# Aggregation tiles of a graph layer taken in two column halves on one Trainium2 core

## The chip, the cores and the metric

The kernel runs on one core of one Trainium2 chip. Its time is the device time of one execution in microseconds. The kernel before was run three times: 1660.79 us is the median, 1660.56 the lowest, 1660.93 the highest. A further execution was taken by the hardware profiler; every row of the profile shown here is from that one.

## The reference

Inputs: x is 8 x 2048 x 512 (fp32), adj is 2048 x 2048 of 0 and 1 (int32), W is 512 x 1024, b has 512 entries.

```
Wi, Wj = W[:, :512], W[:, 512:]
mi = x @ Wi.T                      # per batch, 2048 x 512
mj = x @ Wj.T
a = adj as float; deg = a.sum(axis=1)
g = deg[None, :, None] * (mi + b) + einsum('ij,bjo->bio', a, mj)
out = layernorm(x + g)             # over the last axis, eps 1e-5, no scale or shift
```

## The kernel before, in words

The work goes batch by batch (8 of them). A batch has 16 row tiles of 128 rows.

In the projection phase each row tile of x (already transposed, 128 x 512) is multiplied with both halves of W. For precision x and W are split into a high part, a low part and a difference: 4 matmuls of the differences go to `cross_ps` (L295), 8 of high and low parts to `main_ps` (L305, L307), all 128x128 weights against 128x512 moving columns in fp32r. ScalarE copies cross_ps out, VectorE combines (L502 for mj, L510 for mi). mj stays on chip as `mj_hi` and `mj_lo`, for all 2048 rows of the batch. mi goes to DRAM. POOL makes the difference part `x_df` (L247) from what ScalarE's `parts` has written (x_hi, x_lo).

In the aggregation phase each of the 16 output tiles is a sum over 16 blocks of adj, once with mj_hi and once with mj_lo: 32 matmuls of 512 columns into one PSUM bank, `agg_ps0` or `agg_ps1` in turn (L329). The adj block for a tile is widened to fp32r by ScalarE in one copy of 128x2048 (L411, `widen`), two tiles ahead, after the tile that used the same buffer has finished. A tile starts when adjT is there and when VectorE has summed the tile before last (`sum_ready`). VectorE does, in program order, the `residual` of the next tile (L538: mi times deg plus x), then `normalise` of this one: sum with PSUM (L544), statistics (L546), aggregate (L548), add eps (L550), root on ScalarE (L415), reciprocal and one Newton step (L553 to L561), and the final scaling (L563). SyncE stores the tile.

Batch 0 carries extra work: adj is loaded in 64 chunks, cast to int8 on ScalarE and counted into `deg_part` by VectorE (L521, L524, `count_chunk`); four times (`degrees`, L314) TensorE sums 512 counts over the partitions by 4 matmuls with a 2-column vector of ones into `deg_ps`, and VectorE copies these out (L529). Batch 0 is unrolled, batches 1 to 6 are a loop with inner loops over groups of tiles (the aggregation's inner loop on TensorE does two tiles a turn, 7 turns), batch 7 has inner loops of its own.

Nothing but program order on each engine and the semaphores sets the order; there is no scheduler. The 8 PSUM banks are used by main_ps (2), cross_ps (2), agg_ps (2) and deg_ps (1).

Of the kernel before, what the change touches and what calls it, by code (L numbers as in the profile page):

```python
# [5 lines left out]
def bass_adj_resnorm(nc, x, xt, adjt, wt, b, out):  # L6
    fp32 = mybir.dt.float32
# [5 lines left out]
    ALU = mybir.AluOpType  # L13
# [4 lines left out]
    DO = wt.shape[2]  # L18
    P = 128
    NT = N // P  # L20
# [6 lines left out]
    NP = NT // 2  # L27
    TILES = NB * NT
    WARM_UP = 48
    LN = 7  # L30
    EPS = 1e-5
    HI_BITS = 0xFFFFF000
    S = 4096.0
# [5 lines left out]
    with ctx:  # L39
        def sb(name, shape, dt):  # L40
            return ctx.enter_context(nc.sbuf_tensor(name, shape, dt))

        def pb(name):
            return ctx.enter_context(nc.psum_tensor(name, [P, 512], fp32))

        def sem(name):
            return ctx.enter_context(nc.semaphore(name))
# [23 lines left out]
        deg = sb("deg", [P, NT], fp32)  # L71
        ones = sb("ones", [P, 2], fp32)
        warm = sb("warm", [P, P], bf16)
        stats = sb("stats", [P, 6], fp32)
        mean_var = sb("mean_var", [P, 2], fp32)
        var_eps = sb("var_eps", [P, 1], fp32)
        std = sb("std", [P, 1], fp32)
# [3 lines left out]

        main_ps = [pb(f"main_ps{h}") for h in range(2)]
        cross_ps = [pb(f"cross_ps{h}") for h in range(2)]
        agg_ps = [pb(f"agg_ps{s}") for s in range(2)]
        deg_ps = pb("deg_ps")

        w_stage = [r[0], r[1], r[2], r[3], mi_in[0], mi_in[1], deg_part, mi]
        w_top = [mj, cross[1]]
# [28 lines left out]
        zeroed = sem("zeroed")  # L117
        mib_ready = sem("mib_ready")
        res_ready = sem("res_ready")
        agg_done = sem("agg_done")  # L120
        sum_ready = sem("sum_ready")
        ln_step = sem("ln_step")
        std_ready = sem("std_ready")
# [158 lines left out]
        @block.tensor  # L282
        def _(pe):
            def project(n, s, h, first):
                half = 1 - h
                if first and h == 0:
                    pe.wait_ge(w_ready, DK)
                if first and h == 1:
                    pe.wait_ge(w_ready, 2 * DK)
                if h == 0:  # L290
                    pe.wait_ge(x_df_ready, n + 1)
                if not first:
                    pe.wait_ge(cross_ready, 2 * n - 1 + h)
                for k in range(DK):
                    last = nc.tensor.matmul(cross_ps[h][:, :], x_df[s][:, k * P:(k + 1) * P],  # L295
                                            W_df[:, half * DK + k, :], start=(k == 0), stop=(k == DK - 1))
                last.then_inc(cross_done, 1)
                if first and h == 0:
                    pe.wait_ge(w_hi_ready, DK)
                if first and h == 1:  # L300
                    pe.wait_ge(w_hi_ready, 2 * DK)
                if not first:
                    pe.wait_ge(mj_ready if h == 0 else mi_ready, n)
                for k in range(DK):
                    nc.tensor.matmul(main_ps[h][:, :], x_hi[s][:, k * P:(k + 1) * P],  # L305
                                     W_hi[:, half * DK + k, :], start=(k == 0), stop=False)
                    last = nc.tensor.matmul(main_ps[h][:, :], x_lo[s][:, k * P:(k + 1) * P],  # L307
                                            W_lo[:, half * DK + k, :], start=False, stop=(k == DK - 1))
                last.then_inc(main_done, 1)

            def degrees(q):
                pe.wait_ge(deg_part_ready, NT * (q + 1))
                for t in range(TPB):
                    last = nc.tensor.matmul(deg_ps[:, 2 * t:2 * t + 2], deg_part[:, t * P:(t + 1) * P], ones[:, :],  # L314
                                            start=True, stop=True)
                last.then_inc(deg_in_psum, 1)

            def aggregate(bt, i, s, first, wait_free):
                m = NT * bt + i
                if wait_free:  # L320
                    pe.wait_ge(sum_ready, m - 1)
                pe.wait_ge(adjT_ready, m + 1)
                if first:
                    pe.wait_ge(mj_lo_ready, NT * bt + NT - 1)
                for j in range(NT):
                    if first and j == NT - 1:
                        pe.wait_ge(mj_lo_ready, NT * bt + NT)
                    for part in (mj_hi, mj_lo):
                        last = nc.tensor.matmul(agg_ps[s][:, :], adjT[s][:, j, :], part[:, j, :],  # L329
                                                start=(j == 0 and part is mj_hi),  # L330
                                                stop=(j == NT - 1 and part is mj_lo))
                last.then_inc(agg_done, 1)

            def batch(bt):
                zero = known(bt) and bt == 0
                final = known(bt) and bt == NB - 1

                def proj(g):
                    for u in range(GT):
                        n = NT * bt + GT * g + u  # L340
                        for h in range(2):
                            project(n, u % 2, h, zero and known(g) and g == 0 and u == 0)
                            if zero and g == 2 and u == 0 and h == 0:
                                degrees(0)

                over_groups(pe, zero, False, proj)

                if zero:
                    for i in range(NT):
                        if i == 1:  # L350
                            degrees(1)
                        if i == 7:
                            degrees(2)
                        if i == 11:
                            degrees(3)
                        aggregate(0, i, i % 2, i == 0, i >= 2)
                else:
                    for i in range(2):
                        aggregate(bt, i, i, i == 0, True)
                    with pe.Fori(1, NP) as k:  # L360
                        for i in range(2):
                            aggregate(bt, 2 * k + i, i, False, True)

            pe.wait_ge(zeroed, 2)
            with pe.Fori(0, WARM_UP // 4) as _:
                for _ in range(4):
                    nc.tensor.matmul(agg_ps[0][:, 0:P], warm[:, :], warm[:, :], start=True, stop=True)
            over_batches(pe, batch)

        @block.scalar  # L370
        def _(act):
# [39 lines left out]
                nc.scalar.activation(adjT[s][:, :, :], adjT8[:, :, bass.ds(i * P, P)], ACT.Copy).then_inc(adjT_ready, 1)  # L411

            def root(m):
                act.wait_ge(ln_step, LN * m + 3)
                nc.scalar.activation(std[:, :], var_eps[:, :], ACT.Sqrt).then_inc(std_ready, 1)  # L415

            for order in range(DK):
# [51 lines left out]
        def _(dve):  # L469
# [57 lines left out]
            def take_degrees(q):  # L527
                dve.wait_ge(deg_in_psum, q + 1)
                nc.vector.tensor_copy(deg[:, q * TPB:(q + 1) * TPB],  # L529
                                      deg_ps[:, 0:2 * TPB].rearrange("p (t c) -> p t c", c=2)[:, :, 0]  # L530
                                      ).then_inc(deg_ready, 1)

            def residual(m, i, u, turn):
# [6 lines left out]

            def normalise(m, u, s):
                dve.wait_ge(res_ready, m + 1)
                dve.wait_ge(agg_done, m + 1)
                nc.vector.tensor_tensor(r[u][:, :], agg_ps[s][:, :], r[u][:, :], ALU.add).then_inc(sum_ready, 1)  # L544
                dve.drain()
                nc.vector.bn_stats(stats[:, :], r[u][:, :]).then_inc(ln_step, 1)  # L546
                dve.drain()
                nc.vector.bn_aggr(mean_var[:, :], stats[:, :]).then_inc(ln_step, 1)  # L548
                dve.wait_ge(ln_step, LN * m + 2)
                nc.vector.tensor_scalar_add(var_eps[:, :], mean_var[:, 1:2], EPS).then_inc(ln_step, 1)  # L550

                dve.wait_ge(std_ready, m + 1)
                nc.vector.reciprocal(inv0[:, :], std[:, :]).then_inc(ln_step, 1)  # L553
                dve.wait_ge(ln_step, LN * m + 4)
                nc.vector.scalar_tensor_tensor(newton[:, 0:1], inv0[:, :], var_eps[:, :], inv0[:, :],
                                               ALU.mult, ALU.mult).then_inc(ln_step, 1)
                dve.wait_ge(ln_step, LN * m + 5)
                nc.vector.tensor_scalar(newton[:, 1:2], newton[:, 0:1], -0.5, 1.5,
                                        ALU.mult, ALU.add).then_inc(ln_step, 1)
                dve.wait_ge(ln_step, LN * m + 6)  # L560
                nc.vector.tensor_tensor(inv_std[:, :], inv0[:, :], newton[:, 1:2], ALU.mult).then_inc(ln_step, 1)  # L561
                dve.wait_ge(ln_step, LN * m + 7)
                nc.vector.tensor_scalar(r[u][:, :], r[u][:, :], mean_var[:, 0:1], inv_std[:, :],  # L563
                                        ALU.subtract, ALU.mult).then_inc(norm_ready, 1)

# [89 lines left out]
```

## Time and profile before

| | |
|---|---|
| median of the runs | 1660.79 us |
| profiled execution | 1659.85 us |
| its span, first to last instruction | 1658.0 us |
| TensorE busy | 1639.1 us, 99% |
| VectorE, ScalarE, POOL busy | 851.4, 665.0, 504.9 us |
| share of the chain by L329 | 56% |
| mean granted TensorE clock | 0.996 |

The chain of waits is followed back from the last instruction; its pieces tile the span, so their shares are time that was on the path. The granted clock is a share of 2.4 GHz. The ends of matmuls are modelled and matmuls overlap, so distances between starts are to be read, not the durations.

### The profile page before, as it was taken

The numbers are of one execution on the slowest core, as the hardware profiler recorded it, in microseconds if no ns is written. First come the engines' busy times: TensorE is split into PE (matmuls) and PEld (weight loads), VectorE is DVE, ScalarE is ACT, GpSimd is POOL, SyncE is SP. The second block draws the span as 40 slices with busy tenths as digits, with TensorE's granted clock in tenths as the row PEclk, the third lists the DMA queues.
The fourth block names the chain that finished last, engine by engine and source line by source line (L and its number), as shares of the span: only waits on it lengthen the run. The fifth ranks groups of instructions, "written<-read, shape, count | busy, mean of one in ns | idle before, by whom it ended". The sixth has DMA issues, their size and how long they took to land.

```text
span 1658.0 us, 24935 instructions
## 1 busy us (share of the span) xinstructions
PE 1639.1 (99%) x7248; PEld 1354.8 (82%) x7248; DVE 851.4 (51%) x1884; ACT 665.0 (40%) x970; POOL 504.9 (30%) x390
## 2 busy tenths in 40 slices
PE   7999999999999999999999999999999999999998
PEld 5888888888888888888888888888888888888886
DVE  7768754455444544444544554444454445444544
ACT  5665435423344323442345332453225533255221
POOL 2542124311343113431134311443114421144210
PEclk8999999999999999999999999999999999999999
DMA  5656522333224332333322432224322343232432
GB/s 172 190 185 221 187 81 89 126 115 101 81 97 126 108 108 76 101 127 108 98 85 94 128 106 95 90 93 133 109 87 89 101 129 105 82 102 82 127 114 70
DMA packets 102698, 187.26 MB, mean 113 GB/s; under 512 B 11408, under 2 KB 11408, under 8 KB 102672
## 3 DMA queue, kind: packets, MB, share of 16 engines
q1 hardware_dynamic: 84528, 153.92, 29.0%
q10 hardware_dynamic: 18144, 33.04, 6.5%
q8 instruction: 11, 0.18, 0.0%
q14 instruction: 15, 0.12, 0.0%
HBM read 119.80 MB, written 67.11 MB: 113 GB/s over the span
## 4 chain that ended last, share of the span: by engine, by line
PE 96%; DVE 1%; DMA 1%; issue 1%; ACT 0%; SPq 0%; POOL 0%; DVEq 0%; ACTq 0%
PE agg_ps L329 56%; PE main_ps L305 13%; PE main_ps L307 13%; PE cross_ps L295 13%; DMA mi_dram<-mi 1%; DVE W_lo L479 0%; DVE deg_part L524 0%; PE deg_ps L314 0%; DMA mi_in<-in_wt 0%; ACT x_lo L382 0%; DVE mj L476 0%; DVE cross L476 0%; DVE mi L510 0%; DVE deg_part L521 0%; DVE x_raw L492 0%
## 5 line engine op out<-in xcount | busy, mean ns | idle before, releaser
L329 PE MATMUL agg_ps<-mj_lo,adjT 128*128 128x512 f32 x2048 | 797.9, 390 | 0.0
L329 PE MATMUL agg_ps<-mj_hi,adjT 128*128 128x512 f32 x2048 | 797.8, 390 | 0.0
L411 ACT ACTIVATE adjT<-adjT 128x2048 fp32r (+1 forms) x128 | 245.3, 1917 | 552.1 <-PE agg_ps L329 552.1
L329 PEld LDWEIGHTS agg_ps<-mj_hi,adjT 128*128 128x128 f32 x2048 | 384.4, 188 | 79.9
L329 PEld LDWEIGHTS agg_ps<-mj_lo,adjT 128*128 128x128 f32 x2048 | 384.8, 188 | 79.3
L305 PE MATMUL main_ps<-W_hi,x_hi 128*128 128x512 f32 x1024 | 400.0, 391 | 1.4 <-DVE mi L510 1.4
L307 PE MATMUL main_ps<-W_lo,x_lo 128*128 128x512 f32 x1024 | 399.7, 390 | 0.0
L258 POOL TENSOR_TENSOR mi_in<-mi_in,bias 128x512 f32<-128x512 f32 x128 | 166.0, 1300 | 651.3 <-DMA mi_in<-mi_dram 651.3
L295 PE MATMUL cross_ps<-W_df,x_df 128*128 128x512 f32 x1024 | 275.8, 392 | 9.6 <-POOL x_df L247 8.2
L252 POOL TENSOR_TENSOR mj_lo<-mj,mj_hi 128x512 f32 (+1 forms) x128 | 172.4, 1347 | 277.6 <-ACT mj_hi L399 277.6
L544 DVE TENSOR_TENSOR r<-agg_ps,r 128x512 f32<-128x512 f32 x128 | 88.4, 691 | 316.7 <-PE agg_ps L329 316.6
L395 ACT ACTIVATE cross<-cross_ps 128x512 f32<-128x512 f32 x256 | 150.6, 588 | 214.5 <-PE cross_ps L295 210.3
L295 PEld LDWEIGHTS cross_ps<-W_df,x_df 128*128 128x128 f32 x1024 | 192.0, 188 | 52.4 <-issue 8.3
L247 POOL TENSOR_TENSOR x_df<-x_top,x_lo 128x512 fp32r<-128x512 f32 x128 | 166.3, 1299 | 203.9 <-ACT x_lo L382 203.6
L305 PEld LDWEIGHTS main_ps<-W_hi,x_hi 128*128 128x128 f32 x1024 | 192.7, 188 | 42.5 <-DVE mi L510 2.3
L307 PEld LDWEIGHTS main_ps<-W_lo,x_lo 128*128 128x128 f32 x1024 | 193.0, 188 | 40.0
L502 DVE SCALAR_TENSOR_TENSOR mj<-main_ps,cross 128x512 f32<-128x512 f32 x128 | 88.3, 690 | 206.2 <-PE main_ps L307 199.2
L510 DVE SCALAR_TENSOR_TENSOR mi<-main_ps,cross 128x512 f32<-128x512 f32 x128 | 88.5, 691 | 129.4 <-PE main_ps L307 109.1
L538 DVE SCALAR_TENSOR_TENSOR r<-mi_in,deg,r 128x512 f32<-128x512 f32 x128 | 96.5, 756 | 53.8 <-DMA r<-in_x 43.1
L380 ACT ACTIVATE x_hi<-x_top 128x512 fp32r<-128x512 f32 x128 | 80.8, 631 | 65.5 <-PE main_ps L307 63.8
L546 DVE BATCH_NORM_STATS2 stats<-r 128x6 f32<-128x512 f32 x128 | 88.9, 695 | 11.6
L492 DVE TENSOR_TENSOR x_raw<-x_raw,x_top 128x512 f32<-128x512 f32 x128 | 88.7, 693 | 4.4
(43 smaller groups left out, 586.5 us busy)
## 6 DMA issues: line engine op xcount, KB each, us to landing
mi_dram<-mi SPq DMA_DIRECT2D x128, 256.0 KB, 2.0
mi_in<-mi_dram SPq DMA_DIRECT2D x128, 256.0 KB, 2.7
r<-in_x SPq DMA_DIRECT2D x128, 256.0 KB, 2.7
out<-r SPq DMA_DIRECT2D x128, 256.0 KB, 2.0
x_raw<-in_xt ACTq DMA_DIRECT2D x126, 256.0 KB, 2.7
adj_in<-in_adjt SPq DMA_DIRECT2D x64, 256.0 KB, 3.1
r<-in_wt SPq DMA_DIRECT2D x4, 256.0 KB, 5.3
x_raw<-in_xt SPq DMA_DIRECT2D x2, 256.0 KB, 3.8
```

The costliest lines, as they stand in the source:

```text
L247: pool.tensor_tensor(x_df[s][:, :], x_top[:, :], x_lo[s][:, :].bitcast(fp32), ALU.subtract).then_inc(x_df_ready, 1)
L252: pool.tensor_tensor(mj_lo[:, bass.ds(t, 1), :].rearrange("p t d -> p (t d)"), mj[:, :], mj_hi[:, bass.ds(t, 1), :].rearrange("p t d -> p ...
L258: pool.tensor_tensor(mi_in[u % 2][:, :], mi_in[u % 2][:, :], bias[:, :], ALU.add).then_inc(mib_ready, 1)
L295: last = nc.tensor.matmul(cross_ps[h][:, :], x_df[s][:, k * P:(k + 1) * P], W_df[:, half * DK + k, :], start=(k == 0), stop=(k == DK - 1))
L305: nc.tensor.matmul(main_ps[h][:, :], x_hi[s][:, k * P:(k + 1) * P], W_hi[:, half * DK + k, :], start=(k == 0), stop=False)
L307: last = nc.tensor.matmul(main_ps[h][:, :], x_lo[s][:, k * P:(k + 1) * P], W_lo[:, half * DK + k, :], start=False, stop=(k == DK - 1))
L329: last = nc.tensor.matmul(agg_ps[s][:, :], adjT[s][:, j, :], part[:, j, :], start=(j == 0 and part is mj_hi), stop=(j == NT - 1 and part i ...
L395: nc.scalar.activation(cross[h][:, :], cross_ps[h][:, :], ACT.Copy).then_inc(cross_ready, 1)
L411: nc.scalar.activation(adjT[s][:, :, :], adjT8[:, :, bass.ds(i * P, P)], ACT.Copy).then_inc(adjT_ready, 1)
L492: nc.vector.tensor_tensor(x_raw[s][:, :], x_raw[s][:, :], x_top[:, :], ALU.subtract).then_inc(x_rest_ready, 1)
L538: nc.vector.scalar_tensor_tensor(r[u][:, :], mi_in[u % 2][:, :], deg[:, bass.ds(i, 1)], r[u][:, :], ALU.mult, ALU.add).then_inc(res_ready, 1)
L546: nc.vector.bn_stats(stats[:, :], r[u][:, :]).then_inc(ln_step, 1)
```

## The change

Each aggregation tile is computed in two halves of 256 columns, each in a PSUM bank of its own: all 32 matmuls of columns 0 to 255 first, then all 32 of columns 256 to 511. A new semaphore `agg_half_done` is raised between them. VectorE sums the first half and takes its statistics, then waits for `agg_done` and does the same for the second; the aggregate (bn_aggr) now merges two groups of statistics. One of two drains goes, and two semaphore waits stand in its place. The statistics count one more step, so LN is 8. The two extra banks take the place of deg_ps: the degree sums go to `agg_ps[1][1]` the first time and to `main_ps[0]` the other three, with waits for mj_ready and for the copy of the last degrees; before the aggregation of batch 0 TensorE waits for the first of these copies.

```diff
-        agg_ps = [pb(f"agg_ps{s}") for s in range(2)]
-        deg_ps = pb("deg_ps")
+        agg_ps = [[pb(f"agg_ps{s}{q}") for q in range(2)] for s in range(2)]
+        deg_ps = [agg_ps[1][1], main_ps[0], main_ps[0], main_ps[0]]
...
             def degrees(q):
                 pe.wait_ge(deg_part_ready, NT * (q + 1))
+                if q:
+                    pe.wait_ge(mj_ready, NT)
+                    pe.wait_ge(deg_ready, q)
...
-                for j in range(NT):
-                    if first and j == NT - 1:
-                        pe.wait_ge(mj_lo_ready, NT * bt + NT)
-                    for part in (mj_hi, mj_lo):
-                        last = nc.tensor.matmul(agg_ps[s][:, :], adjT[s][:, j, :], part[:, j, :],
-                                                start=(j == 0 and part is mj_hi),
-                                                stop=(j == NT - 1 and part is mj_lo))
+                for half in range(2):
+                    cols = slice(DH * half, DH * (half + 1))
+                    for j in range(NT):
+                        if first and half == 0 and j == NT - 1:
+                            pe.wait_ge(mj_lo_ready, NT * bt + NT)
+                        for part in (mj_hi, mj_lo):
+                            last = nc.tensor.matmul(agg_ps[s][half][:, 0:DH], adjT[s][:, j, :], part[:, j, cols],
+                                                    start=(j == 0 and part is mj_hi),
+                                                    stop=(j == NT - 1 and part is mj_lo))
+                    if half == 0:
+                        last.then_inc(agg_half_done, 1)
                 last.then_inc(agg_done, 1)
...
                 if zero:
+                    pe.wait_ge(deg_ready, 1)
...
             def normalise(m, u, s):
                 dve.wait_ge(res_ready, m + 1)
+                dve.wait_ge(agg_half_done, m + 1)
+                nc.vector.tensor_tensor(r[u][:, 0:DH], agg_ps[s][0][:, 0:DH], r[u][:, 0:DH],
+                                        ALU.add).then_inc(half_sum_ready, 1)
+                dve.wait_ge(half_sum_ready, m + 1)
+                nc.vector.bn_stats(stats[:, 0, :], r[u][:, 0:DH]).then_inc(ln_step, 1)
                 dve.wait_ge(agg_done, m + 1)
-                nc.vector.tensor_tensor(r[u][:, :], agg_ps[s][:, :], r[u][:, :], ALU.add).then_inc(sum_ready, 1)
+                nc.vector.tensor_tensor(r[u][:, DH:DO], agg_ps[s][1][:, 0:DH], r[u][:, DH:DO],
+                                        ALU.add).then_inc(sum_ready, 1)
+                dve.wait_ge(sum_ready, m + 1)
+                nc.vector.bn_stats(stats[:, 1, :], r[u][:, DH:DO]).then_inc(ln_step, 1)
                 dve.drain()
-                nc.vector.bn_stats(stats[:, :], r[u][:, :]).then_inc(ln_step, 1)
-                dve.drain()
-                nc.vector.bn_aggr(mean_var[:, :], stats[:, :]).then_inc(ln_step, 1)
+                nc.vector.bn_aggr(mean_var[:, :], stats[:, :, :]).then_inc(ln_step, 1)
```

TensorE, in the middle of the first aggregation tile of a batch in the loop, before (agg_ps0 and adjT0 are the bank and the block buffer of the even tiles):

```order
L329 MATMUL agg_ps0<-mj_lo,adjT0 128x512
L327 REGISTER_ALU
L329 MATMUL agg_ps0<-mj_hi,adjT0 128x512
L329 MATMUL agg_ps0<-mj_lo,adjT0 128x512
L322 REGISTER_ALU
L329 MATMUL agg_ps1<-mj_hi,adjT1 128x512
```

and now (agg_ps00 and agg_ps01 are the two halves' banks of the same tile):

```order
L337 MATMUL agg_ps00<-mj_lo,adjT0 128x256
L335 REGISTER_ALU
L337 MATMUL agg_ps00<-mj_hi,adjT0 128x256
L337 MATMUL agg_ps00<-mj_lo,adjT0 128x256
L337 MATMUL agg_ps01<-mj_hi,adjT0 128x256
L337 MATMUL agg_ps01<-mj_lo,adjT0 128x256
```

Where the next tile used to begin after 32 matmuls, the second half of the same tile begins, with the same adjT0; the next tile follows after 64.

VectorE, one tile in the last group of batch 7, before (r0 is the tile's row buffer):

```order
L538 SCALAR_TENSOR_TENSOR r1<-mi_in1,deg,r1 128x512 [waits r_loaded1,mib_ready]
L544 TENSOR_TENSOR r0<-agg_ps0,r0 128x512 [waits agg_done,res_ready]
L546 BN_STATS stats<-r0 128x6
L548 BN_AGGR mean_var<-stats 128x2
L550 TENSOR_SCALAR var_eps<-mean_var 128x1 [waits ln_step]
```

and now:

```order
L549 SCALAR_TENSOR_TENSOR r1<-mi_in1,deg,r1 128x512 [waits r_loaded1,mib_ready]
L555 TENSOR_TENSOR r0<-agg_ps00,r0 128x256 [waits agg_half_done,res_ready]
L558 BN_STATS stats<-r0 128x6 [waits half_sum_ready]
L560 TENSOR_TENSOR r0<-agg_ps01,r0 128x256 [waits agg_done]
L563 BN_STATS stats<-r0 128x6 [waits sum_ready]
L565 BN_AGGR mean_var<-stats 128x2
L567 TENSOR_SCALAR var_eps<-mean_var 128x1 [waits ln_step]
```

One sum and one statistics have become two of each, the first pair behind the new semaphore, the second behind agg_done. All else of the tile stands as it did.

## Rows read from the trace of the kernel before

**Rows 1.** The page: busy us and share by engine; the chain by line

```profile
PE 1639.1 (99%) x7248; PEld 1354.8 (82%) x7248; DVE 851.4 (51%) x1884; ACT 665.0 (40%) x970; POOL 504.9 (30%) x390
...
PE agg_ps L329 56%; PE main_ps L305 13%; PE main_ps L307 13%; PE cross_ps L295 13%; DMA mi_dram<-mi 1%; DVE W_lo L479 0%; DVE deg_part L524 0%; PE deg_ps L314 0%; DMA mi_in<-in_wt 0%; ACT x_lo L382 0%; DVE mj L476 0%; DVE cross L476 0%; DVE mi L510 0%; DVE deg_part L521 0%; DVE x_raw L492 0%
```

**Rows 2.** The page's groups: out<-in, count | busy us, mean ns | idle before, releaser

```profile
L329 PE MATMUL agg_ps<-mj_lo,adjT 128*128 128x512 f32 x2048 | 797.9, 390 | 0.0
...
L411 ACT ACTIVATE adjT<-adjT 128x2048 fp32r (+1 forms) x128 | 245.3, 1917 | 552.1 <-PE agg_ps L329 552.1
...
L544 DVE TENSOR_TENSOR r<-agg_ps,r 128x512 f32<-128x512 f32 x128 | 88.4, 691 | 316.7 <-PE agg_ps L329 316.6
```

**Rows 3.** The chain in order of time, batch 1's end: start us, us, what

```profile
315.55 116.05 PE agg_ps L329 x512
431.60 0.91 PE cross_ps L295 x4
...
437.07 1.19 PE cross_ps L295 x4
```

**Rows 4.** Stretches: length, busy us (count) of PE, PEld, DVE, ACT, POOL; PEclk

```profile
9.00:19.00 10.00, 4.75 (x11) 3.82 (x12) 9.66 (x16) 4.19 (x7) 1.26 (x1) 0.50 0.52 190
...
320.00:430.00 110.00, 110.00 (x487) 91.17 (x486) 56.45 (x151) 29.91 (x29) 20.68 (x16) 1.00 0.35 108
```

**Rows 5.** Timeline of TensorE's matmuls at the low clock: start us, us

```profile
16.53 0.63 PE L307 MATMUL main_ps<-W_lo,x_lo 128*128 128x512 f32 x1
...
18.66 0.63 PE L305 MATMUL main_ps<-W_hi,x_hi 128*128 128x512 f32 x1
```

**Rows 6.** Timeline of weight loads at the first degree product

```profile
66.81 0.97 PEld L314 LDWEIGHTS deg_ps<-ones,deg_part 128*128 128x128 f32 x8 [0.93 <-DVE deg_part L524]
67.69 0.77 PEld L295 LDWEIGHTS cross_ps<-W_df,x_df 128*128 128x128 f32 x4
```

**Rows 7.** Timeline of weight loads, then matmuls, behind the third degree product

```profile
161.90 0.19 PEld L329 LDWEIGHTS agg_ps<-mj_hi,adjT 128*128 128x128 f32 x1
162.01 0.19 PEld L329 LDWEIGHTS agg_ps<-mj_lo,adjT 128*128 128x128 f32 x1
...
161.92 0.49 PE L329 MATMUL agg_ps<-mj_hi,adjT 128*128 128x512 f32 x1
162.25 0.40 PE L329 MATMUL agg_ps<-mj_lo,adjT 128*128 128x512 f32 x1
```

**Rows 8.** VectorE's groups, each form apart

```profile
L546 DVE BATCH_NORM_STATS2 stats<-r 128x6 f32<-128x512 f32 x128 | 88.9, 695 | 11.6
...
L561 DVE TENSOR_TENSOR inv_std<-inv,newton 128x1 f32<-128x1 f32 x128 | 20.4, 159 | 4.7 <-DVE newton L558 0.3
```

**Rows 9.** Timeline of VectorE in batch 0, tiles 9 and 10

```profile
184.10 0.69 DVE L544 TENSOR_TENSOR r<-agg_ps,r 128x512 f32<-128x512 f32 x1
...
190.60 0.75 DVE L538 SCALAR_TENSOR_TENSOR r<-mi_in,deg,r 128x512 f32<-128x512 f32 x1
191.35 0.69 DVE L544 TENSOR_TENSOR r<-agg_ps,r 128x512 f32<-128x512 f32 x1
```

**Rows 10.** Timeline of VectorE, then ScalarE, in a tile of batch 1

```profile
366.43 0.69 DVE L544 TENSOR_TENSOR r<-agg_ps,r 128x512 f32<-128x512 f32 x1 [3.00 <-PE agg_ps L329]
...
366.46 1.92 ACT L411 ACTIVATE adjT<-adjT 128x2048 fp32r x1 [5.11 <-PE agg_ps L329]
368.40 0.20 ACT L415 ACTIVATE std<-var_eps 128x1 f32<-128x1 f32 x1
```

**Rows 11.** Timeline of POOL at the start of batch 2

```profile
435.64 1.29 POOL L247 TENSOR_TENSOR x_df<-x_top,x_lo 128x512 fp32r<-128x512 f32 x1 [17.44 <-ACT x_lo L382]
```

**Rows 12.** Timeline of the end

```profile
1651.42 0.39 PE L329 MATMUL agg_ps<-mj_lo,adjT 128*128 128x512 f32 x1
1651.92 0.69 DVE L544 TENSOR_TENSOR r<-agg_ps,r 128x512 f32<-128x512 f32 x1 [3.66 <-PE agg_ps L329]
```

**Rows 13.** Timeline of TensorE at the last degree product

```profile
191.08 0.95 PE L314 MATMUL deg_ps<-ones,deg_part 128*128 128x2 f32 x8
```

## What the change was predicted to do

> **What bounds the kernel now.** I read the page's busy shares and chain first. TensorE is busy for 99% of the span, the chain by line gives 95% of the span to TensorE's first four lines, 56% to the aggregation L329 alone [rows 1]; VectorE at 51% and ScalarE at 40% are not close. The costliest groups say the same from the other side: the sum L544 and the copy L411 stand idle for hundreds of microseconds because they wait for TensorE, and L329 has no idle time before it (its mj_hi half reads like the mj_lo half shown) [rows 2]. So the waits that this change goes at (VectorE waiting for a tile) cost nothing as they stand, and what counts is how many matmuls TensorE starts and how far apart.
>
> A matmul's "mean ns of one" (390) is not its price, since matmuls overlap. The price is the distance between starts, which the chain of waits gives best: 512 matmuls of 512 columns in one piece of 116.05 us [rows 3], 226.66 ns each, over 16 tiles, with every change of PSUM bank, every wait at a tile's head and seven turns of the loop inside. 128 tiles of 32 are 4096 x 226.66 = 928.4 us, and 928.4 / 1658.0 = 56%, as the page has it.
>
> Where do 226.66 ns come from? In this stretch the granted clock is 1.00, which is the 2.4 GHz level [rows 4], and 512 columns at one per cycle are 213.3 ns. 13.3 ns are left over. At the low level (granted 0.50, 1.2 GHz [rows 4]) five matmuls of the same size lie 2.13 us apart, 426 ns each [rows 5]: 512 columns at 1.2 GHz are 426.7, and nothing is left over. So beside the streaming there is something that does not slow with the array's clock and shows only at the high level.
>
> Each matmul also has a weight load of its own. Where the matmuls have only 2 columns, eight loads pass in 67.69 - 66.81 = 0.88 us [rows 6], 110 ns each, and two loads with nothing between them start at 161.90 and 162.01, again 110 ns [rows 7]. Where the first load is exposed, the next matmul starts at 162.25, 0.33 us after 161.92 [rows 7]: about 110 plus 213. In the steady stream it is 226.66, so a load does hide behind the stream before it, all but at most the 13.3 ns.
>
> **The change part by part.** *TensorE, added.* The 32 matmuls of 512 columns of a tile become 64 of 256, with 64 weight loads: the second half takes the same sixteen adjT blocks again. Columns streamed are the same, matmuls and loads double (4096 more of each). The trace holds no 256-column matmul, so I bound it. A stream of 256 columns is 106.7 ns. From below, the load alone can be the limit: 110 ns, a pair 220, 6.7 less than one matmul now: 4096 x -6.7 = -27 us. From above, nothing overlaps: 110 + 106.7 = 216.7, a pair 433, +207 each, +847 us. Between them the nearest row is the steady stream [rows 3]. If its 13.3 ns are paid once per matmul, one of 256 columns takes 106.7 + 13.3 = 120.0 ns; the load of 110 fits under that, barely. A pair costs 240.0, 13.3 more than now, and 4096 x 13.34 = +54.6 us. I take this value: a surplus that vanishes when the array is slower looks like a fixed stage per instruction, in parallel with the array, and the load hides in the stream already.
>
> [...]
>
> *TensorE, moved.* The four degree products keep their 16 matmuls and go to other banks. They wait in addition for mj_ready and deg_ready; the copy of the first degrees is before the aggregation in the program and the others lie several tiles before the next product. Behind such a wait stands the whole aggregation, but I cost it at 0. The bank changes in mid-tile cost 0 too, as the 16 at tile heads in the 116.05 us do. The loop's body grows from 64 to 128 matmuls; its 7 turns in each of 7 batches cost nothing now. If instruction fetch began to show, the nearest row is the stall after a batch's start (a cross product of 1.19 us where others take 0.91 [rows 3]), 0.3 us: 49 x 0.3 = 15 us at most, in the range only.
>
> *VectorE, added.* Per tile one sum and one statistics of 512 columns become two of 256. A tensor_tensor takes 691 ns at 512 columns and 159 at one [rows 8], so 256 should take 159 + 532/2 = 425; the statistics, 695 at 512, by the same slope 428. That is 850 - 691 = +0.16 and +0.16 us a tile, and one drain fewer. In a tile of batches 1 to 7 VectorE idles 3.00 us before its sum [rows 10], so this is hidden. Its waits come earlier: while VectorE stands at agg_half_done the second half's sum is behind it, which cannot start anyway, and the residual of the next tile is ahead of it. The exposed case is batch 0, where four counts stand in a tile: sums start at 184.10 and 191.35, 7.25 us apart, and VectorE has no idle between (three such tiles stand in a row) [rows 9]. Per tile it becomes 7.25 + 0.32 + 0.08 (one more start) = 7.65, and TensorE's tile becomes 64 x 0.120 = 7.68. Still hidden, just: cost 0. With TensorE at its old 7.25 it would lose 0.4 us in each of three tiles against the 0.5 us that the last count (it ends at 190.60) now has before the degree product that starts at 191.08 [rows 13], and the price would be some 0.7 us once.
>
> *VectorE, removed.* After the last matmul of a tile only half a sum and half the statistics remain: (691 - 425) + (695 - 428) = 0.53 us earlier. In the steady tiles nobody waits for it: ScalarE widens the next block until 368.38 and takes the root at 368.40 [rows 10], so half of this is lost already there, and TensorE needs this tile's bank only a tile later. At a batch's start TensorE's stall comes from x_df, which POOL starts at 435.64 after ScalarE's parts [rows 11], and these wait for TensorE's own first products: no gain. It counts once, at the very end, where the sum follows the last matmul and the statistics, the root, the scaling and the store follow the sum, with nothing beside them [rows 12]: -0.5 us.
>
> **The sum.** The profiled execution took 1659.85 us (span 1658.0 and 1.85 around it). 1659.85 + 54.6 - 0.5 = 1713.95. The median of the runs shown is 1660.79, 0.9 above the profiled one, so for a median I say 1714.5.
>
> **Rivals.**
> *A, my forecast: a fixed 13.3 ns per matmul.* 1714.5. With 1 ns either way on the 120 (8192 x 1 = 8 us), its own range is 1706 to 1724. Chance 0.60.
> *B, the surplus is a share of the columns (a moving read a little slower than the array).* Then 256 columns cost half of 226.66, 113.3 ns, still above the load's 110, and a pair costs what one costs now. For it: it too vanishes at 1.2 GHz, and no row of another width speaks against it. Against it: nothing but the form of the surplus. The span moves by -0.5 for the tail and +0.7 for batch 0: 1661, the same. This is the rival on the other side, and it holds from the point where 256-column matmuls start 113.3 ns apart or less. Chance 0.08; 0.02 more for a surplus of a few ns, between B and A.
> *C, the load sets the rhythm, at 110 ns.* 8192 x 0.110 = 901, -27 and batch 0's VectorE gives some of it back: 1636. For it: the 2-column rows. Against it: the surplus of 13.3 would have to go away. Chance 0.04.
> *D, load and surplus add up*, since the load now fills the whole stream: 110 + 13.3 = 123.3, up to 125. 8192 x 0.125 = 1024, +95.6: 1756. For it: the load is no longer 100 ns shorter than the stream but 3 ns longer, so whatever hid in that slack is exposed. Chance 0.20, with 1724 to 1758 all counted here.
> *E, loads and streams in series.* 216.7 ns each, +847: about 2507. Against it: 226.66 in the steady stream where the exposed case shows 0.33 us. A fall to 1.2 GHz would end in the same place (2 x 213 ns a pair), and nothing in rows 4 suggests it, TensorE being busy throughout. Chance 0.06.
> [...]
>
> **How the numbers follow.** A and D hold 0.80, and 1700 to 1758 takes both in; outside are B, C and what lies between B and A (0.14) below and E (0.06) above. A difference under 0.2% (3.3 us) can't be told from none here. Faster is C and a bit of B: 0.05. Same is most of B: 0.07. Slower is A, D, E and what lies between B and A: 0.88.
>
> **What the changed profile would show.** The piece of 512 matmuls in the chain becomes 1024 in 122.9 us (120.0 each) under A, 116.05 under B, 112.6 under C, 128 under D. The gaps between batches stay. VectorE's busy time grows by 128 x 0.32 = 41 us to about 892, with none of it in the chain; L329's place holds 59% or so of the span. After the last matmul VectorE's first instruction should be the second half's sum of about 0.43 us. I am wrong if the mean start distance of a 256-column matmul is outside 118.7 to 121.3 ns, or if the aggregation shows idle TensorE between matmuls.

## The result and the profile after

The changed kernel takes 1712.54 us (median of 4 runs, 1712.21 to 1713.08) against 1660.67 us for the one before (4 runs). The ratio is 1.0314 with a 95% interval of 1.0298 to 1.0329: 3.1% slower, 51.9 us. Its profiled execution took 1712.42 us with a span of 1710.6 us. Forecast were 1714.5 us, 1706 to 1724 for the likeliest case and 1700 to 1758 in all.

The page of the changed kernel, busy shares and chain by line, against [rows 1]:

```profile
PE 1691.5 (99%) x11344; PEld 1568.6 (92%) x11344; DVE 882.4 (52%) x2140; ACT 653.2 (38%) x970; POOL 505.1 (30%) x390
...
PE agg_ps L337 57%; PE main_ps L308 13%; PE main_ps L310 13%; PE cross_ps L298 12%; DMA mi_dram<-mi 2%; DVE deg_part L535 0%; DVE W_lo L490 0%; DMA mi_in<-in_wt 0%; SPq L167 0%; PE main_ps L320 0%; DVE mj L487 0%; DVE cross L487 0%; DVE deg_part L532 0%; DVE x_raw L503 0%; POOL x_df L250 0%
```

11344 matmuls instead of 7248 are the 4096 more that the change adds. TensorE is as full as before, and "99% busy" says nothing of the 52 us more that the same arithmetic takes. What moved is the weight loads: 82% to 92% of the span.

The granted clock in the aggregation is 1.00 as before (the last number but two; the columns are those of [rows 4]):

```profile
330.00:440.00 110.00, 110.00 (x919) 110.00 (x918) 58.63 (x179) 28.38 (x29) 18.16 (x14) 1.00 0.32 98
```

The groups of the changed kernel by line and form, against [rows 2] and [rows 8]; the columns are as there:

```profile
L337 PE MATMUL agg_ps<-mj_hi,adjT 128*128 128x256 f32 x4096 | 983.7, 283 | 0.0
L337 PEld LDWEIGHTS agg_ps<-mj_lo,adjT 128*128 128x128 f32 x4096 | 786.4, 192 | 0.3
...
L563 DVE BATCH_NORM_STATS2 stats<-r 128x6 f32<-128x256 f32 x128 | 54.8, 428 | 4.4
L560 DVE TENSOR_TENSOR r<-agg_ps,r 128x256 f32<-128x256 f32 x128 | 54.1, 423 | 286.1 <-PE agg_ps L337 286.1
L555 DVE TENSOR_TENSOR r<-agg_ps,r 128x256 f32<-128x256 f32 x128 | 53.5, 418 | 7.2 <-PE agg_ps L337 7.2
```

and the same group of weight loads in the kernel before:

```profile
L329 PEld LDWEIGHTS agg_ps<-mj_lo,adjT 128*128 128x128 f32 x2048 | 384.8, 188 | 79.3
```

The forecast durations of the halves, 425 and 428 ns, are 423 (418 for the first half) and 428. The group of the aggregation's weight loads for mj_lo had 79.3 us of idle before its loads in total, and now has 0.3: one load follows the other without a gap.

The chain of the changed kernel in order of time at the end of batch 1 and the start of batch 2, against [rows 3]:

```profile
322.52 122.87 PE agg_ps L337 x1024
445.39 0.93 PE cross_ps L298 x4
...
450.86 0.91 PE cross_ps L298 x4
...
532.46 122.87 PE agg_ps L337 x1024
```

122.87 us for 1024 matmuls are 119.99 ns each; 120.0 was forecast. From 256 to 512 columns the distance grows by 226.66 - 119.99 = 106.67 ns, 0.4167 ns a column or 2.4 columns per ns at a granted clock of 1.00. That rate is the "2.4" of the prediction and of what follows; 119.99 - 256 / 2.4 = 13.3 ns are left over. The stall of 0.3 us that stood on the cross product at 437.07 is gone (0.91 at 450.86), and that was not forecast. A batch is now 532.46 - 322.52 = 209.94 us from aggregation to aggregation.

The end of the changed kernel, against [rows 12]:

```profile
1704.75 0.28 PE L337 MATMUL agg_ps<-mj_lo,adjT 128*128 128x256 f32 x1
1705.07 0.42 DVE L560 TENSOR_TENSOR r<-agg_ps,r 128x256 f32<-128x256 f32 x1 [2.88 <-PE agg_ps L337]
...
1708.12 0.33 SPq L228 DMA_DIRECT2D out<-r  x1
```

and the store of the kernel before, which belongs behind them:

```profile
1655.54 0.33 SPq L225 DMA_DIRECT2D out<-r  x1
```

The store is issued 3.05 us after the last sum starts; before it was 1655.54 - 1651.92 = 3.62 us. That is 0.57 us earlier, forecast 0.53.

### The profile page after: what moved, and what is told of

It reads as the page before. It is cut to its first block, busy times and chain, and to the rows that moved or that the text cites. A ratio compares the mean times of both kernels' runs of the same rounds, so it can differ in the third digit from the quotient of the medians.

```text
span 1710.6 us, 33258 instructions
## 1 busy us (share of the span) xinstructions
PE 1691.5 (99%) x11344; PEld 1568.6 (92%) x11344; DVE 882.4 (52%) x2140; ACT 653.2 (38%) x970; POOL 505.1 (30%) x390
## 4 chain that ended last, share of the span: by engine, by line
PE 95%; DMA 2%; DVE 2%; issue 1%; SPq 0%; ACT 0%; POOL 0%; DVEq 0%; ACTq 0%
PE agg_ps L337 57%; PE main_ps L308 13%; PE main_ps L310 13%; PE cross_ps L298 12%; DMA mi_dram<-mi 2%; DVE deg_part L535 0%; DVE W_lo L490 0%; DMA mi_in<-in_wt 0%; SPq L167 0%; PE main_ps L320 0%; DVE mj L487 0%; DVE cross L487 0%; DVE deg_part L532 0%; DVE x_raw L503 0%; POOL x_df L250 0%
## 5 line engine op out<-in xcount | busy, mean ns | idle before, releaser
L337 PE MATMUL agg_ps<-mj_hi,adjT 128*128 128x256 f32 x4096 | 983.7, 283 | 0.0
L337 PE MATMUL agg_ps<-mj_lo,adjT 128*128 128x256 f32 x4096 | 983.5, 283 | 0.0
L337 PEld LDWEIGHTS agg_ps<-mj_lo,adjT 128*128 128x128 f32 x4096 | 786.4, 192 | 0.3
L337 PEld LDWEIGHTS agg_ps<-mj_hi,adjT 128*128 128x128 f32 x4096 | 786.4, 192 | 0.3
L560 DVE TENSOR_TENSOR r<-agg_ps,r 128x256 f32<-128x256 f32 x128 | 54.1, 423 | 286.1 <-PE agg_ps L337 286.1
L410 ACT ACTIVATE mj_hi<-mj 128x512 f32 (+1 forms) x128 | 79.9, 624 | 2.4 <-DVE mj L513 1.5
```

The source lines that it names most:

```text
L337: last = nc.tensor.matmul(agg_ps[s][half][:, 0:DH], adjT[s][:, j, :], part[:, j, cols], start=(j == 0 and part is mj_hi), stop=(j == NT - ...
```

## The experiments

The theory after the result: all of the loss is the distance of starts, 106.7 ns of stream plus a fixed 13.3 ns, paid 4096 times more; VectorE's earlier work gives back 0.5 us at the end and 1.5 us at five batch starts.

**One part of the change at a time.** First TensorE's part alone; VectorE waits for the whole tile and reads both banks in one instruction of 512 columns.

```diff
...
+        agg_both = [ctx.enter_context(nc.psum_tensor(f"agg_ps{s}", [P, 2, 512], fp32)) for s in range(2)]
...
-                dve.wait_ge(agg_half_done, m + 1)
...
                 dve.wait_ge(agg_done, m + 1)
...
+                nc.vector.tensor_tensor(r[u][:, :].rearrange("p (q d) -> p q d", q=2), agg_both[s][:, :, 0:DH],
+                                        r[u][:, :].rearrange("p (q d) -> p q d", q=2), ALU.add).then_inc(sum_ready, 1)
+                dve.drain()
+                nc.vector.bn_stats(stats[:, 0, :], r[u][:, :]).then_inc(ln_step, 1)
...
```

Expected:

> TensorE's part of the change alone: 64 matmuls of 256 columns a tile in two banks, VectorE waits for the whole tile and does one sum and one statistics of 512 columns as before. Theory 1 (fixed price per matmul, and the batch-start stall hangs on ScalarE's root, which follows VectorE's statistics): the distance of starts is 120.0 ns, a cross product of 1.19 us stands again in the chain about 5.7 us after five of the batch starts (0.3 us each), and the end is 0.5 us longer than in the changed kernel: 1712.5 + 1.5 + 0.5 = 1714.5 us. Theory 2 (the stalls went because the tiles became longer, not because VectorE became earlier): the stalls stay away and only the end comes back: 1713.0 us. If VectorE's earlier work were worth more than that, the time would be above 1716.

Measured: 1713.86 us (5 runs), ratio to the kernel before 1.0325 (1.0311 to 1.0339). Its chain at the same place:

```profile
322.73 122.87 PE agg_ps L338 x1024
...
451.09 1.19 PE cross_ps L299 x4
...
532.99 122.87 PE agg_ps L338 x1024
```

The rhythm is the changed kernel's to the hundredth of a microsecond, and the stall is back (it stands at five batch starts, as before). This kernel is 53.8 us above the kernel before of its own runs, the changed one 51.9 us above its own. The 2.0 us between them is the size forecast by theory 1, but the two intervals overlap, so it is the rows, not the totals, that decide against theory 2: a batch is 532.99 - 322.73 = 210.26 us here against 209.94 in the changed kernel, 0.3 us more at the same TensorE work.

Then VectorE's part alone.

```diff
...
-                for half in range(2):
...
-                            last = nc.tensor.matmul(agg_ps[s][half][:, 0:DH], adjT[s][:, j, :], part[:, j, cols],
+                        last = nc.tensor.matmul(agg_ps[s][0][:, :], adjT[s][:, j, :], part[:, j, :],
...
-                dve.wait_ge(agg_half_done, m + 1)
+                dve.wait_ge(agg_done, m + 1)
...
+                nc.vector.tensor_tensor(r[u][:, DH:DO], agg_ps[s][0][:, DH:DO], r[u][:, DH:DO],
...
```

Expected:

> VectorE's part alone: TensorE computes 32 matmuls of 512 columns a tile in one bank, VectorE takes sum and statistics in two halves of 256, all after the tile is done. Theory 1: distance of starts 226.7 ns again, VectorE busy 31 us more than in the kernel before and hidden, the root 0.3 us later after each tile, so 0.3 us more at the end and 0.3 us more in each of the stalls at a batch's start, now 7 of them: 1660.7 + 0.3 + 7 x 0.3 = 1663 us. Theory 2 (VectorE's extra work is what made the changed kernel slower, through batch 0 or otherwise): most of the 52 us would show here, 1700 or more.

Measured: 1661.97 us (11 runs) against 1660.02; ratio 1.0012 (1.0003 to 1.0021). The change's instructions on VectorE cost 2 us where they come after the tile, not 52. The chain shows where:

```profile
315.30 116.07 PE agg_ps L335 x512
437.04 1.19 PE cross_ps L298 x4
...
1455.03 1.10 PE cross_ps L298 x4
```

The tiles run at the old 226.7 ns. A piece of more than 1 us stands now at seven batch starts instead of five (two were at 0.93 to 0.95 us before), and the wait in front of it has grown too: the aggregation starts at 315.30 and this cross product at 437.04, 121.74 us later, where it was 121.52 [rows 3]. So VectorE's later end reaches TensorE at batch starts, 0.2 us each.

**Other widths.**

```diff
-    DH = DO // 2
+    CUT = (384, 320)
...
-                    cols = slice(DH * half, DH * (half + 1))
+                    cols = (slice(0, CUT[s]), slice(CUT[s], DO))[half]
...
```

The index s is 0 for even tiles (384 + 128 columns) and 1 for odd ones (320 + 192); TensorE's outputs and VectorE's slices follow.

Expected:

> The changed kernel with other cuts: even tiles 384 + 128 columns, odd tiles 320 + 192. Theory 1 (stream plus a fixed 13.3 ns, or the load alone at 111.7 ns, whichever is longer): distances of starts 173.3 and 111.7 ns in even tiles, 146.7 and 111.7 in odd tiles; a pair costs 285.0 and 258.4, the mean 45.0 more than 226.7, 4096 x 45.0 = +184: about 1844 us. Theory 2 (the surplus at 512 columns is a share of the columns, 6.25%, and the 120 ns measured at 256 columns are a weight load slowed by the stream beside it): 170.0 and 120 ns, 141.7 and 120 ns, the mean pair 275.9: about 1861 us. Theory 3 (load and surplus add where the load is longer than the stream): 173.3 and 125, 146.7 and 125: about 1897 us.

Measured: 1842.72 us (one run), forecast by theory 1 as 1844. The chain, then the timeline of TensorE in an even tile (384, then 128 columns) and an odd one (320, then 192):

```profile
339.17 139.09 PE agg_ps L338 x1024
```

```profile
342.33 0.33 PE L338 MATMUL agg_ps<-mj_lo,adjT 128*128 128x384 f32 x1
...
343.54 0.33 PE L338 MATMUL agg_ps<-mj_hi,adjT 128*128 128x384 f32 x1
...
346.76 0.28 PE L338 MATMUL agg_ps<-mj_hi,adjT 128*128 128x128 f32 x1
...
347.99 0.28 PE L338 MATMUL agg_ps<-mj_lo,adjT 128*128 128x128 f32 x1
...
348.74 0.31 PE L338 MATMUL agg_ps<-mj_hi,adjT 128*128 128x320 f32 x1
...
349.91 0.31 PE L338 MATMUL agg_ps<-mj_hi,adjT 128*128 128x320 f32 x1
...
353.04 0.27 PE L338 MATMUL agg_ps<-mj_hi,adjT 128*128 128x192 f32 x1
...
356.28 0.27 PE L338 MATMUL agg_ps<-mj_lo,adjT 128*128 128x192 f32 x1
```

Seven steps of 384 columns take 1.21 us, 173 ns; eleven of 128 columns 1.23 us, 112 ns; eight of 320 columns 1.17 us, 146 ns. In the odd tile's second part, 29 steps of 192 columns take 3.24 us, 111.7 ns. The granted clock of the stretch from 330 to 430 us is 1.00 here too. Per pair the chain has 139.09 / 512 = 271.7 ns, and theory 1's mean is (285.0 + 258.4) / 2 = 271.7. Theory 2 (170, 142, 120 ns) and theory 3 (125 for the short ones) fall. So the start distance in this fp32r stream is columns / 2.4 + 13.3 ns at the widths 512, 384, 320 and 256, and 111 to 112 ns at 192 and 128, whatever the columns. The weight loads of the 128-column matmuls start just as far apart, 17 steps in 1.90 us, 111.8 ns, so I read this distance as the load's. By these numbers the load should bind below some 236 columns, where the first equals 111.7; that edge is an estimate, the widths on either side of it that were run are 192 and 256. In quarters of 128 a matmul should take the 112 ns seen here and not 128 / 2.4 + 13.3 = 66.7 ns, an estimate from this run.

**The operand type.** In the kernel in one piece and in the one in halves, adjT, mj_hi and mj_lo become bf16.

```diff
-        adjT = [sb(f"adjT{s}", [P, NT, P], fp32r) for s in range(2)]
-        mj_hi = sb("mj_hi", [P, NT, DO], fp32r)
-        mj_lo = sb("mj_lo", [P, NT, DO], fp32r)
+        adjT = [sb(f"adjT{s}", [P, NT, P], bf16) for s in range(2)]
+        mj_hi = sb("mj_hi", [P, NT, DO], bf16)
+        mj_lo = sb("mj_lo", [P, NT, DO], bf16)
...
```

The first of the two runs is the kernel in one piece, with nothing else of it changed. Expected of it:

> [...] It asks whether the 13.3 ns belong to 4-byte operands. [...] Theory 2 (every matmul with a weight load of its own pays it): 226.7 ns and 1660.7 us.

Expected of the kernel in halves:

> The changed kernel (two halves of 256 columns) with adjT, mj_hi and mj_lo in bf16. [...] Theory 2 (the 13.3 ns are paid whatever the type): 120.0 ns, 1712.5 us. Theory 3 (the weight load is the bound at 256 columns, at 111.7 ns for any type): a pair 223.4, 1645 us.

Measured: 1616.67 us in one piece (4 runs, ratio 0.9735, 0.9718 to 0.9751) and 1625.76 us in halves (4 runs, ratio 0.9797, 0.9781 to 0.9814), both against 1659.96. The chain of the first, of the second, and the second's weight loads:

```profile
333.56 13.76 PE agg_ps L329 x63
347.37 13.76 PE agg_ps L329 x63
```

```profile
312.24 111.80 PE agg_ps L337 x1024
```

```profile
L337 PEld LDWEIGHTS agg_ps<-mj_hi,adjT 128*128 128x128 bf16 x4096 | 401.0, 98 | 48.2 <-issue 2.1
```

In the first, one matmul in 64 has no record in this stretch: the pieces start 13.81 us apart, 64 x 215.8 ns. In the second 111.80 / 1024 = 109.2 ns. Both are columns / 2.4 (213.3 and 106.7 ns) plus 2.5 ns, at a granted clock of 1.00 (330 to 430 us), so the 226.7 and 120.0 ns that theory 2 has in the two expectations fall. The surplus follows the operand type: 13.3 ns in fp32r (at 512, 384, 320 and 256 columns), 2.5 ns in bf16 (at 512 and 256). With bf16 the load record is 98 ns instead of 192, and at 256 columns the distance, 109.2 ns, is below 111.7 ns (theory 3 falls). Halving the tiles in bf16 costs 4096 x 2.5 = 10 us, less the 2 us that it gives back; the two medians lie 9.1 us apart.

**The stall at the batch start.** In the kernel before, ScalarE's `parts(n + 1)` at the head of a tile becomes `parts(n + 2)` at the end of the tile before, so that the last one of a batch precedes the aggregation.

```diff
...
+            parts(1, 1)
...
-                        if not (final and last_group and u == GT - 1):
-                            parts(n + 1, (u + 1) % 2)
                         take_cross(n, 0)
...
                         top_of_mj(n, t)
...
+                        if not (final and last_group and u >= GT - 2):
+                            parts(n + 2, u % 2)
```

Expected:

> The kernel before, with ScalarE's two part copies of an x tile moved from the start of the tile before to the end of the one before that, so that at a batch's end they stand ahead of the aggregation instead of behind its last root; everything else as before. Theory 1 (the stall of 0.3 us at five batch starts is the chain last statistics, root, part copies, x_df): it goes and nothing else moves: 1660.7 - 1.5 = 1659.2 us. Theory 2 (the stall comes from TensorE's own first products or from the loop's branch): it stays, 1660.7 us.

Measured: 1658.39 us (11 runs) against 1660.02, ratio 0.9989 (0.9980 to 0.9998). The chain at the start of batch 2:

```profile
431.67 0.91 PE cross_ps L295 x4
...
437.11 0.91 PE cross_ps L295 x4
```

The stall is gone: 1.6 us less in the medians and 1.5 us in the spans (1656.5 against 1658.0) for five of 0.3. The last tile's root still starts 2.08 us after the aggregation's end, as before. Theory 2 falls.

**Both together.** The bf16 kernel in one piece with the same move.

Expected:

> The bf16 kernel in one piece with ScalarE's part copies moved ahead of the aggregation. If both effects hold and add up: 1616 - 1.5 = 1614.5 us, the fastest version so far. If the move is worth nothing here: 1616 us.

Measured: 1614.60 us (4 runs, 1613.08 to 1614.84), ratio 0.9728 (0.9712 to 0.9744). That is 2.7% below the kernel before and the fastest of all here. That the move adds to bf16 is not shown by the times: the range of the bf16 kernel without it (1613.87 to 1618.08) overlaps. The chains show it. The same piece near the head of two successive aggregations, without the move and then with it:

```profile
311.97 10.74 PE agg_ps L329 x49
...
509.86 10.74 PE agg_ps L329 x49
```

```profile
309.06 10.74 PE agg_ps L329 x49
...
506.64 10.74 PE agg_ps L329 x49
```

A batch takes 197.89 us without the move and 197.58 with it, 0.3 us less, as in fp32r.

## Why the prediction was right, and where it was not

*The distance of starts* carried the sum: 4096 x (2 x 119.99 - 226.66) = +54.6 us, as forecast. What made it foreseeable was to take the steady stream's 226.66 apart into stream and surplus. That the surplus is paid per matmul and not as a share of the columns was no reading of a row: the rows at the low clock fit both, as the prediction says itself under rival B, and A was preferred for the form of the surplus. In that the choice was a bet that came out; the change's own 119.99 ns and the widths 320 and 384 show it. Rival B wanted 113.3 ns at 256 columns, and D (load and surplus add) falls with 119.99 there and with the 112 ns at 128 columns. E wanted 216.7. Rival C's mechanism exists, at 111 to 112 ns rather than 110, but only where the columns are few (192 and 128 here). The prediction's 110 ns came in part from degree products, of which the profile records eight for the program's four, so they were not loads of this stream. The 0.02 for a surplus of a few ns, between B and A, rests on no row: no fp32r matmul in the aggregation of these runs shows one, 13.3 ns are left over at all four widths of 256 and more, and 2.5 ns appeared only in bf16. The 1616 us in the expectation of the last run stand in the same way on a distance in bf16 that no run had shown when it was put on record; the bf16 kernel in one piece then took 215.8 ns a matmul and 1616.67 us.

*Nothing for the batch starts* was wrong. The prediction said that x_df follows ScalarE's parts, "and these wait for TensorE's own first products: no gain". ScalarE's timeline shows otherwise, before (root, then x_hi):

```profile
433.68 0.20 ACT L415 ACTIVATE std<-var_eps 128x1 f32<-128x1 f32 x1 [6.67 <-DVE var_eps L550]
434.41 0.63 ACT L380 ACTIVATE x_hi<-x_top 128x512 fp32r<-128x512 f32 x1 [0.53 <-PE main_ps L307]
```

and after, with POOL's x_df behind it:

```profile
446.85 0.20 ACT L426 ACTIVATE std<-var_eps 128x1 f32<-128x1 f32 x1 [7.48 <-DVE var_eps L567]
447.58 0.63 ACT L391 ACTIVATE x_hi<-x_top 128x512 fp32r<-128x512 f32 x1 [0.53 <-issue]
...
448.81 1.29 POOL L250 TENSOR_TENSOR x_df<-x_top,x_lo 128x512 fp32r<-128x512 f32 x1 [17.66 <-ACT x_lo L393]
```

x_hi comes 0.73 us after the start of the root in both. The row of before names TensorE as the releaser, but the row of after has the same 0.53 us and names no engine: they are no wait for TensorE. They lie where ScalarE's program goes from one loop to the next; what fills them the rows do not show. In the program the product that these parts wait for is that of a tile of the batch before. So VectorE's earlier statistics pull x_df forward. Before, x_df ended at 435.64 + 1.29 = 436.93, 0.14 us ahead of the product at 437.07 that needs it [rows 11]; now it ends at 450.10, 0.76 us ahead of the one at 450.86. Five stalls of 0.3 us go. With them the spans close: 1658.0 + 54.6 - 0.5 - 1.5 = 1710.6, the span measured. The prediction's own sum would give 1713.95 + 0.9 = 1714.9 for the median, not the 1714.5 that it states.

*The end* gave 0.57 us (forecast 0.53). *Batch 0's VectorE* stays hidden, as forecast: no row has TensorE waiting for VectorE's sums in an aggregation, and TensorE's break for the last degree product stays at 0.81 us from its start to the next matmul's (191.08 to 191.89 before, 196.01 to 196.82 now). The four-count tiles take VectorE

```profile
189.50 0.41 DVE L560 TENSOR_TENSOR r<-agg_ps,r 128x256 f32<-128x256 f32 x1
...
195.42 0.74 DVE L549 SCALAR_TENSOR_TENSOR r<-mi_in,deg,r 128x512 f32<-128x512 f32 x1
...
196.87 0.41 DVE L560 TENSOR_TENSOR r<-agg_ps,r 128x256 f32<-128x256 f32 x1
...
198.08 0.15 DVE L567 TENSOR_SCALAR var_eps<-mean_var 128x1 f32<-128x1 f32 x1
```

7.37 us from sum to sum, against 7.25 before and 7.65 forecast: 0.12 us more, not 0.40. The row of the kernel before that closes the same stretch is

```profile
193.14 0.15 DVE L550 TENSOR_SCALAR var_eps<-mean_var 128x1 f32<-128x1 f32 x1
```

From residual to var_eps it was 193.14 - 190.60 = 2.54 us [rows 9] and is 198.08 - 195.42 = 2.66. The forecast added up durations; what was mis-sized is the same as with matmuls, for here too records overlap (the first half's statistics start at 196.53 and last 0.43 us, the second sum starts at 196.87), and there is one drain less, whose worth was not measured apart.

*VectorE's busy time* on the page grew by 31 us, not 41. The instructions themselves took what was forecast: the four groups of halves have 217.2 us against 177.3 for the two of 512, and all of VectorE's groups together 917.0 against 875.5, 41.5 us more. The page has 882.4 and 851.4, 34.6 and 24.1 us less than the groups' sums: it counts a moment in which two records overlap once, and that is where the 10 us went. *L329's place* was forecast at 59% of the span and is 57%; the prediction's own numbers give 57% too (8192 x 0.120 = 983 us). *Degree sums in other banks, longer loop body*: no row shows a cost, as forecast.

## What to carry to other kernels

Where TensorE is the bound, as it is here with 99% busy, price a change by matmuls times start distance, and split that distance. Here it was 0.4167 ns a column at a granted clock of 1.00 plus a fixed 13.3 ns (fp32r) or 2.5 ns (bf16) per matmul, and no less than 111 to 112 ns in a stream of fp32r matmuls with a weight load each. Halving the columns doubled the fixed part, so an overlap gained that way had to be worth more than 4096 matmuls added x 13.3 ns (fp32r) or 2.5 ns (bf16); in fp32r it was worth 2 us against 54.6. Price VectorE's instructions by the distance of their starts too: durations added up gave 0.40 us more for a tile with four counts, and it was 0.12. Before crediting or denying a gain downstream, check the named releaser against the same distance in another place: here the 0.53 us ahead of x_hi were the same with TensorE named and with no engine named, and they were no wait for TensorE.

## What the runs showed of the hardware that I had not expected

The fixed part per matmul depends on the operand type: 13.3 ns in fp32r and 2.5 ns in bf16, at the same 128x128 weights and at a granted clock of 1.00. Carrying mj in two bf16 parts instead of two fp32r parts gains 4096 x 10.86 = 44.5 us here (measured: 43.3) for no other change; what the two bf16 parts do to the precision of mj was not measured. What in the fp32r matmul costs the 13.3 ns, the weights or the moving columns, stays open: no run here mixed the two.
